# Moving the slots of the MoE layer's stages in a software-pipelined four-layer decoder

**Profiler page.** One profiled execution on the slowest core, in us unless ns is written; L12 is line 12 of the kernel. 1 busy time (PEld: TensorE's weight loads), 2 busy tenths in 40 slices (PEclk: granted clock), 3 DMA queues, 4 the chain that ended last, 5 costly groups with the idle time before them and its releaser, 6 DMA issues. The chain is left out here.

```text
span 1831.1 us, 41714 instructions
## 1 busy us (share of the span) xinstructions
PE 1658.8 (91%) x14731; PEld 1222.1 (67%) x14793; DVE 1424.5 (78%) x3949; ACT 1212.5 (66%) x4785; POOL 739.0 (40%) x928
## 2 busy tenths in 40 slices
PE   8999999999999998799999997618988999999998
PEld 7886568999655564346678885315556766767667
DVE  5766887777898998988857775878998777777765
ACT  3447996665799994169954442626986676666676
POOL 2235880000466883147710000025765444434445
PEclk9999999999776997789999998759999999999999
DMA  9000000000000000000000001100000000000000
GB/s 296 1 1 2 2 2 2 1 2 2 2 2 2 2 2 1 1 1 2 2 2 2 2 2 52 60 0 1 2 2 1 1 1 1 1 1 1 1 1 25
DMA packets 11678, 22.28 MB, mean 12 GB/s; under 512 B 5200, under 2 KB 8528, under 8 KB 10832
## 3 DMA queue, kind: packets, MB, share of 16 engines
q1 hardware_dynamic: 11472, 19.61, 3.3%
HBM read 18.55 MB, written 1.05 MB: 11 GB/s over the span
## 5 line engine op out<-in xcount | busy, mean ns | idle before, releaser
L1692 POOL TENSOR_TENSOR a_probs<-a_probs,a_rinv 128x512 f32<-128x512 f32 (+1 forms) x288 | 271.8, 945 | 180.0 <-DVE a_rinv L1525 176.4
L1315 ACT ACTIVATE a_probs<-bank,a_negmax 128x128 f32<-128x128 f32 x896 | 325.1, 434 | 19.3 <-DVE a_negmax L1494 19.2
L1692 POOL TENSOR_TENSOR c_probs<-c_probs,c_rinv 128x512 f32<-128x512 f32 x192 | 200.0, 1042 | 209.1 <-DVE c_rinv L1525 205.9
L1728 POOL TENSOR_TENSOR a_rstd<-a_ve,neg_half 128x1 f32<-128x1 f32 x128 | 70.2, 548 | 502.1 <-DVE a_ve L1583 501.7
L1315 ACT ACTIVATION_READ_ACCUMULATOR a_probs<-bank,a_negmax 128x1 f32 x896 | 238.0, 275 | 0.0
L1112 PEld LDWEIGHTS bank<-const,a_probs 128*128 128x128 f32 x1024 | 119.5, 147 | 113.6 <-issue 92.9
L1112 PE MATMUL bank<-const,a_probs 128*128 128x128 f32 x1024 | 180.1, 296 | 0.1
L1494 DVE TENSOR_REDUCE a_negmax<-bank 128x4 f32<-128x512 f32 x224 | 151.9, 679 | 21.6 <-PE bank L1083 17.5
L1532 DVE COPY a_probs_t<-bank 128x512 f32<-128x512 f32 (+1 forms) x192 | 118.5, 617 | 26.6 <-PE bank L1112 26.2
L1094 PE MATMUL bank<-state_t,w_L_ffn 128*128 128x128 f32 x1024 | 136.1, 276 | 0.0
L1313 ACT ACTIVATE c_probs<-c_probs,c_negmax 128x256 f32<-128x256 f32 x256 | 126.9, 502 | 0.0
(11 more groups left out here) (269 smaller groups left out, 4378.2 us busy)
## 6 DMA issues: line engine op xcount, KB each, us to landing
w_L_ffn<-in_L_ffn SPq DMA_DIRECT2D x1, 3184.0 KB, 20.5
w_L_xattn<-in_L_xattn SPq DMA_DIRECT2D x1, 2050.0 KB, 8.8
w_L_attn<-in_L_attn SPq DMA_DIRECT2D x3, 512.0 KB, 5.9
w_L_xattn<-in_L_xattn SPq DMA_DIRECT2D x1, 1536.0 KB, 8.6
ctx_t<-in_ctxT SPq DMA_DIRECT2D x1, 1024.0 KB, 12.2
ctx<-in_ctx SPq DMA_DIRECT2D x1, 1024.0 KB, 12.0
out<-state SPq DMA_DIRECT2D x16, 64.0 KB, 1.6
state_t<-in_xT SPq DMA_DIRECT2D x1, 768.0 KB, 8.9
```

What stands on the lines that cost most here:

```text
L1315: op = act.activation(p, bank_of("scores", n)[:, j * width:(j + 1) * width], ACT.Exp, bias=negmax[:, n % PB, j:j + 1], accum_out=rsum[:, n ...
L1692: pool.tensor_tensor(p, p, along(rinv[:, n % PB, 0:heads], wide(kind) // heads), ALU.mult).then_inc(sems["norm_done"], 1)
```

**Old kernel.**

| what | value |
|---|---|
| median of 3 runs | 1832.9 us (1826.57 to 1833.84) |
| profiled execution | 1832.9 us, span 1831.1 us |
| PE (TensorE) busy | 1658.8 us, 91% |
| PEld (weight load) busy | 1222.1 us, 67% |
| DVE (VectorE) busy | 1424.5 us, 78% |
| ACT (ScalarE) busy | 1212.5 us, 66% |
| POOL (GpSimd) busy | 739.0 us, 40% |
| mean granted TensorE clock | 0.946 of full speed |

**Reference program.**

```python
def _L0_ffn_ref(x, router_w, gate_w, gate_b, up_w, up_b, down_w, down_b):
    ...
    router_logits = xf @ router_w.T
    probs = jax.nn.softmax(router_logits, axis=-1)
    topv, topi = jax.lax.top_k(probs, TOP_K)
    mask = jnp.zeros_like(probs).at[jnp.arange(n)[:, None], topi].set(1.0)
    probs = probs * mask
    probs = probs / (probs.sum(axis=-1, keepdims=True) + 1e-09)
    g = jnp.einsum('nd,edf->nef', xf, gate_w) + gate_b
    u = jnp.einsum('nd,edf->nef', xf, up_w) + up_b
    h = jax.nn.silu(g) * u
    expert_out = jnp.einsum('nef,efd->ned', h, down_w) + down_b
    y = jnp.einsum('ne,ned->nd', probs, expert_out)
    ...
x = _layernorm(x + _L0_attn_ref(x, ...), axis=-1)
x = _layernorm(x + _L0_xattn_ref(x, ctx_1024, ctx_1024, ...), axis=-1)
x = _layernorm(x + _L0_ffn_ref(x, ...), axis=-1)
x = _layernorm(x + _L1_attn_ref(x, ...), axis=-1)
...
```

**Patch.** In the tables of slots, for the kind "moe": scores 6 slots ahead become 4; max and front 5 become 3 (the default); second 1 slot behind becomes 0 (the default); the turn and take of the state 8 slots after the last unit become 7; router 27 slots ahead becomes 26 and gateT 4 becomes 6, and the ranking and the choice of experts move with gateT. The entry for "h64c" in "front" is equal to the default and places nothing anew. As slots of a stage never run backwards, the first units of the next layer ("h8p", scores lead 6) are placed behind the last of the moe layer's. No instruction is added or removed.

```diff
 EARLY = {
...
-    "moe": [("router", 27, "dve"), ("gateT", 4, "act"), ("biases", 2, "dve")],
+    "moe": [("router", 26, "dve"), ("gateT", 6, "act"), ("biases", 2, "dve")],
...
 LEAD = {
-    "scores": {"all": 3, "h8": 6, "h8p": 6, "h8r": 6, "moe": 6, "h64c": 4, "h64m": 6, "ffn": 4},
-    "max": {"all": 3, "h8": 6, "h8p": 5, "h8r": 6, "h64c": 4, "h64m": 5, "ffn": 4, "moe": 5},
-    "front": {"all": 3, "h8": 5, "h8p": 4, "h8r": 5, "lin": 2, "h64m": 4, "moe": 5},
+    "scores": {"all": 3, "h8": 6, "h8p": 6, "h8r": 6, "moe": 4, "h64c": 4, "h64m": 6, "ffn": 4},
+    "max": {"all": 3, "h8": 6, "h8p": 5, "h8r": 6, "h64c": 4, "h64m": 5, "ffn": 4},
+    "front": {"all": 3, "h8": 5, "h8p": 4, "h8r": 5, "lin": 2, "h64c": 3, "h64m": 4},
     "norm": {"all": 2, "h8": 4, "h8p": 3, "moe": 1, "ffn": 3},
-    "second": {"all": 0, "h64c": 1, "moe": -1},
+    "second": {"all": 0, "h64c": 1},
...
-    "turn": {"all": 6, "mqa": 5, "h8p": 7, "moe": 8, "h64c": 5, "h64m": 7, "down": 8},
-    "take": {"all": 6, "mqa": 5, "h8p": 7, "moe": 8, "h64c": 5, "h64m": 7, "ffn": 8, "down": 8},
+    "turn": {"all": 6, "mqa": 5, "h8p": 7, "moe": 7, "h64c": 5, "h64m": 7, "down": 8},
+    "take": {"all": 6, "mqa": 5, "h8p": 7, "moe": 7, "h64c": 5, "h64m": 7, "ffn": 8, "down": 8},
```

**Outcome.** Run time went up by 0.65%.

The changed kernel took 1843.88 us, median of 4 runs (1842.51 to 1844.66), against 1833.13 us before (1826.57 to 1833.84, 4 runs): a ratio of 1.0065, 95% interval 1.0042 to 1.009. The profiled execution of after is its longest one, 1848.42 us with a span of 1846.6 us, so 4.5 us of the difference between the two spans belong to that execution and not to the change.

A forecast was written before the change was run, and what follows sets the result against it. The prediction took TensorE to bound the middle of the MoE layer. It summed 0 us steady, 0.5 at the entry and 1.3 at the exit to +1.8 us, from 1832.9 to about 1834.5 us, range 1825 to 1845.

The forecast's parts named there:

- TensorE bounds the middle of the layer: Middle of the MoE layer: TensorE bounds at 20.00 us busy of 20.00, VectorE 14.58 and ScalarE 13.52.
- A down product in the same slot as the later scores waits for nothing new: Middle of the MoE layer: four score banks already make scores of unit n+4 wait for gate n; cost 0 us.
- the steady part: Middle of the MoE layer, between its two ends: the change was claimed to cost 0 us there.
- The two ends: MoE layer's entry, fewer early scores, +0.5 us (-2 to +2); exit, ScalarE's exponentials in the next layer later by 1.3 us.
- A tighter hand-over: MoE layer's exit: clock stays up, up to 3.7 us back, time near 1825 us; faster by over 0.5% had 0.10.
- A slower kernel, near 1843 us: MoE layer's exit and behind: longer idle time, half clock held longer; slower by over 0.5% had 0.15.

**Why the prediction was wrong.**

The prediction was 1834.5 us, no change, with 0.15 on slower by over 0.5%; the kernel took 1843.88 us, slower by 0.65%. The time lay in the range of 1825 to 1845 us, but the forecast was no change, and the loss is clear of the runs' spread. (The recorded sum, 1832.9 + 1.8, is 1834.7 and not 1834.5.)

**Main cause.** The router (the product that gives the router logits), moved from 27 slots ahead to 26, lengthens a ring of in-order queues until it is longer than what had set the step (a step is the time that the MoE layer takes for one batch row). gateT is the transpose of the gate weights on TensorE. Once per step: TensorE runs from gateT to the router; the logits go through VectorE to ScalarE, which loads the Exp table, takes the exponential, loads the Silu table and only then makes the next unit's Silu; VectorE waits for that Silu, gates some units, and behind them ranks the experts and makes the gate weights; TensorE waits for these before the next gateT. No single value goes round; it is the order of instructions in each engine's queue that closes the ring. With the router alone moved the kernel took 1840.38 us, ratio 1.0066 (1.0038 to 1.0093); with gateT alone moved 1829.07 us, ratio 1.0. With the changed leads and gateT left at 4, the router at 26 took 1846.94 us and at 27 it took 1833.87 us. In steps: 11.97 us before, 12.55 us with the router alone moved, 12.08 us with gateT alone, 13.06 us with both and the old leads, 13.00 us in the changed kernel. So gateT costs almost nothing by itself and some 0.5 us per step on top of the router with the old leads, 0.12 us with the new. In the changed kernel, with the routing's Exp replaced by a function that needs no table load, it took 1830.61 us, ratio 1.0007.

The ring in the changed kernel, TensorE (PE; L976 is gateT, L973 the router), VectorE (DVE) and ScalarE (ACT) in order of time; a bracket is idle time just before, and what ended it:

```profile
399.81 0.27 PE L976 MATMUL bank<-const,a_gatew 128*8 128x128 f32 x1 [0.72 <-DVE a_gatew L1472]
...
405.89 0.43 PE L973 MATMUL bank<-w_L_ffn,state_t 128*128 128x64 f32 x2
...
412.81 0.27 PE L976 MATMUL bank<-const,a_gatew 128*8 128x128 f32 x1 [0.71 <-DVE a_gatew L1472]
```

```profile
406.36 0.17 DVE L1426 COPY a_lg<-bank 128x8 f32<-128x8 f32 x1
406.56 0.16 DVE L1450 TENSOR_REDUCE a_lmax<-a_lg 128x1 f32<-128x8 f32 x1
409.12 0.61 DVE L1503 SCALAR_TENSOR_TENSOR a_ends<-bank,w_L_ffn,a_ends 128x128 f32<-128x128 f32 x2 [2.40 <-ACT a_ends L1325]
...
410.68 0.21 DVE L1456 TENSOR_TENSOR a_beat<-a_lg 128x64 f32<-128x64 f32 x1
...
412.43 0.23 DVE L1472 TENSOR_SCALAR a_gatew<-a_pick,a_winv 128x8 f32<-128x8 f32 x1
```

```profile
406.76 0.30 ACT L1367 ACTIVATE a_lexp<-a_lg,a_lmax 128x8 f32<-128x8 f32 x1 [0.42 <-DVE a_lmax L1450]
406.97 0.19 ACT L1367 ACTIVATION_READ_ACCUMULATOR a_lexp<-a_lg,a_lmax 128x1 f32 x1
407.17 1.28 ACT L1325 ACT_TABLE_LOAD   x1
408.46 2.18 ACT L1325 ACTIVATE a_ends<-bank,w_L_ffn 128x128 f32<-128x128 f32 x8
```

gateT to router 399.81 to 405.89, 6.08 us; to the exponential at 406.76, 0.87 us; through the second table load to the gating at 409.12, 2.36 us; two gated units to 410.68, 1.56 us; ranking, choice and the hand-over to gateT at 412.81, 2.13 us. Sum 13.00 us, the step. The Trainium skill, in "ScalarE: Activation LUTs", section "What ACT_TABLE_LOAD costs", gives 1283 ns for the load and a drain of about 1380 ns with every switch. The trace agrees with the first number, 1.28 us; of the second this place shows nothing, since the load begins at 407.17, 0.01 us after the accumulator read ends, and the Silu 1.29 us later. The measurement decides: the second load costs the ring 1.3 us.

Before the change the same pieces were gateT to router 1.44 us (402.35 to 403.79), to the exponential 1.29 us, to the gating 2.36 us, five gated units with the small operations between them 4.75 us, ranking 2.13 us: 11.97 us. But there the logits were copied 0.90 us after the router started, where after the change it is 0.47 us: VectorE was still busy with its own queue. That queue set the step, busy all the time but for one stop, at the table loads (VectorE in order of time, before):

```profile
404.69 0.16 DVE L1426 COPY a_lg<-bank 128x8 f32<-128x8 f32 x1
404.88 0.16 DVE L1450 TENSOR_REDUCE a_lmax<-a_lg 128x1 f32<-128x8 f32 x1
407.44 0.61 DVE L1503 SCALAR_TENSOR_TENSOR a_ends<-bank,w_L_ffn,a_ends 128x128 f32<-128x128 f32 x2 [2.40 <-ACT a_ends L1325]
```

11.97 - 2.40 = 9.57 us of VectorE's own work, and 2.40 us of stop. The ring through TensorE was 1.29 - 0.87 = 0.42 us shorter than that, 11.55 us, and that was the whole slack. One slot more between gateT and the router puts in a unit of TensorE (1.34 us) and the biases product, 1.85 us in all (3.29 us against 1.44), ScalarE's state take adds 0.17 us, and VectorE's stretch loses a gated unit and the biases add, 1.02 us (3.73 against 4.75): 1.85 + 0.17 - 1.02 = 1.00 us against a slack of 0.42 us, so 0.58 us per step, and 12.55 us was measured. In the changed kernel there are 4.64 us more from gateT to the router (6.08 against 1.44) and 3.19 us less of gated units and small operations (1.56 against 4.75): 1.45 us against the slack of 0.42 us, so 1.03 us per step.

Now the steps of the prediction, each in short:

- **TensorE bounds the middle of the layer, as it is busy 20.00 us of 20.00: failed.** The step was 11.97 us with TensorE shown as 20.00 of 20.00, and in the changed kernel with the table loads taken out it was 11.77 us with the same 20.00 of 20.00. VectorE set the step, although it was shown busy only 14.58 us of 20, because each of its steps held one stop of 2.40 us in which it could do nothing else. The Trainium skill says in "Perfetto Trace Analysis", section "Identifying the Most-Contended Engine", that the busy share of matmuls is no good measure of how close the kernel is to the roofline, as they are pipelined. The two steps with one busy share, 11.97 and 11.77 us, agree with that.
- **A down product in the same slot as the later scores waits for nothing new, so the steady part is 0 us: failed, and this is the step that carried the error.** It was argued for the pieces that each unit has (scores, gating, down product). These show one new stop, 0.52 us of VectorE per step for a Silu, outside the ring; with the table loads taken out it stood there just the same, and the step was 11.77 us. The pieces that come once per step, router, gateT and ranking, were not followed at all, although the diff moved two of them. They cost 1.03 us per step, 12.4 us over 12 steps.
- **The two ends cost +1.8 us, 0.5 at the entry and 1.3 at the exit: near in the sum, not in its parts.** The last score product of the next layer starts 13.9 us later, of which 12.4 us are the twelve steps. Of the other 1.5 us, 1.2 lie ahead of the second gateT and about 0.3 behind the fourteenth, where 1.3 were forecast; the wait of 2.26 us for ScalarE, which was said not to come back, is gone. One profile each can't settle such sizes: among the kernels with the old leads the MoE layer's first product starts anywhere from 272.3 to 274.6 us.
- **A tighter hand-over could keep the clock up and give back 3.7 us: nothing came back.** In the 20 us behind the layer's last down product the granted clock was 0.83 in place of 0.54, and over the first 95.8 us 0.81 in place of 0.73. From that product to the last score product of the next layer it took 96.3 us, against 95.8 us before: in those first 20 us ScalarE was busy for 19.39. Nor is the higher clock shown to be the hand-over's: with the old leads and the router alone moved it was 0.91 there.
- **A slower kernel, near 1843 us, through a longer time at the half clock: not what happened.** The measured time is close to that number by luck. The clock was 1.00 in the middle of the layer, where the loss is.

**What stays open.** The steps account for 12.4 us of the changed kernel, whose median rose by 10.8 us (interval 7.7 to 16.5). For the router alone they account for 12 x 0.58 = 7.0 us, and in its profile the MoE layer's last down product starts 7.3 us later, while the runs gave 1.0066, whose interval reaches down to 7 us. With gateT put back in the changed kernel the step was no longer than in the changed kernel itself, but the ratio was 1.0094 against 1.0065. And with the table loads taken out twelve steps take 2.6 us less than before the change, but the time is no shorter. So some us lie outside the twelve steps, and where was not followed. The changed kernel with only its router put back was not run; that the router is the larger part is shown with the old leads, and with the new ones where gateT is at 4.

**What to carry to other kernels.**

In a software pipeline over several in-order queues, follow the pieces that come once per step as carefully as those of every unit: for each, add up the way round through the queues until it comes back to the same place, and set the longest such ring against the step. Moving one product by one slot can put a whole slot of one engine into a ring (here 1.85 us of TensorE) and take out only the shorter work of another (1.02 us of VectorE). A stop that repeats once per step, here VectorE's 2.40 us while ScalarE changes its tables, belongs to the ring and doesn't show in a busy share: VectorE at 73% set the step, and TensorE, shown as full, had 0.2 us of slack in each.

**What the runs showed of the hardware.**

- TensorE shown busy 20.00 us of 20.00 ran the same products at 11.97 us and at 11.77 us per step. So its busy row did not tell a full queue from one with 0.2 us of small gaps in each step.
- A change from Exp to Silu cost 1.28 us of load and almost nothing else at this place (407.17 to 408.46). ScalarE started the load of the Exp table ahead of its logits and, with the load done, still waited 0.36 to 1.04 us for them, so that in effect only the second load of the pair stood in VectorE's stop of 2.40 us. With both loads taken out the stop was 0.97 us, shorter by 1.43 us.
